# Gates of a top-2 MoE spread over hidden rows: a DMA round trip through HBM in place of one-hot matmuls

## What was changed

The gates are no longer cut into parts. They stay fp32, are turned by fp32 transposes, and `gates_out` copies them once, into the rows that `down` reads for the biases. From there a DMA writes the unit's eight rows (16 KB) to HBM, and four DMAs read them back, each filling 128 rows x 512 columns (256 KB) with two experts' gates repeated over 64 rows each. `gate` waits for the DMA of its block and reads SBUF alone. `turn_gates` of a unit moves ahead of both halves of `down`, the four PSUM banks 2 to 5 all go to `up`, and GpSimd builds neither the one-hot matrix nor a bf16 identity.

```diff
-    GR = 3 * E + 1
+    GR = E + 1
...
+        gwide = sb("gwide", [P, 2, NB, HT])
+        gates_row = nc.dram_tensor("gates_row", [U, E, HT], F32).ap()
...
+            def widen_gates(u):
+                sp.wait_ge(turn_read, turn_no("gates", u))
+                sp.dma_start(gates_row[u, :, :], gt[H:H + E, u % 2, NB, :]).then_inc(f_row, 16)
+                past(sp, f_g, NB * (u - 1))
+                sp.wait_ge(f_row, 16 * (u + 1))
+                for k in range(NB):
+                    sp.dma_start(gwide[:, u % 2, k, :],
+                                 gates_row[u, EB * k:EB * (k + 1), :].unsqueeze(1).to_broadcast([EB, H, HT]))\
+                      .then_inc(f_wide[u % 2][k], 16)
+
+            widen_gates(0)
             for u in range(U):
+                if u + 1 < U:
+                    widen_gates(u + 1)
                 h = B // 2 * (u % 2)
                 sp.wait_ge(f_out, u + 1)
...
-            pool.memset(identb[:, :], 0.0).then_inc(zeroed, 1)
-            pool.memset(pick[:, :, :], 0.0).then_inc(zeroed, 1)
...
-            for i in range(3):
-                if i:
-                    pool.wait_ge(picked, i)
-                pool.affine_select(out=pick[:, :, :], in_=pick[:, :, :], compare_op=ALU.not_equal, fill=1.0,
-                                   base=-E * i, pattern=[[-1, E], [0, H]], channel_multiplier=1)\
-                    .then_inc(picked, 1)
...
             def gates_out(u):
                 act.wait_ge(turned, turn_no("gates", u))
-                past(act, f_cf, NB * (u - 1))
-                act.copy(gT[:, u % 2, :], bank[0:GR, 0, :]).then_inc(f_gT, 1)
                 past(act, f_dn, u - 1)
                 act.copy(gt[H:KX, u % 2, NB, :], bank[0:GR, 0, :]).then_inc(turn_read, 1)
...
-                    mm = pe.matmul(bank[0:GR, 0, P * t:P * t + P], g3[:, u // 2 % 2, TH * (u % 2) + t, :],
-                                   identb[:, :], start=True, stop=True)
+                    mm = pe.transpose(bank[0:GR, 0, P * t:P * t + P], gval[:, u // 2 % 2, TH * (u % 2) + t, :],
+                                      ident[:, :])
...
-                past(pe, f_silu, j - 1)
-                pe.matmul(bank[0:m, 2 + j % 2, :], w1[:, P * k:P * k + m], xT2[:, u % 4, :],
+                past(pe, f_silu, j - 3)
+                pe.matmul(bank[0:m, 2 + j % 4, :], w1[:, P * k:P * k + m], xT2[:, u % 4, :],
...
+                turn_gates(u)
                 down(u - 1, range(TH // 2))
                 if u == UA - 2:
                     attn_out(UA + 1)
-                turn_gates(u)
                 down(u - 1, range(TH // 2, TH))
...
-                for k in range(NB):
-                    gates_up(u, k)
-                    if k + 2 < NK:
-                        up(u, k + 2)
+                for k in range(2, NK):
+                    up(u, k)
...
-                small(ALU.mult, gval, oh1[:, :, :], gact[:, :, :], r_val, v)
...
-                dve.tensor_copy(part[0], gval[:, :, :]).then_inc(r_hi, 1)
-                dve.wait_ge(r_hi, v)
-                small(ALU.subtract, grest, gval[:, :, :], part[0], r_rem, v)
-                dve.tensor_copy(part[1], grest[:, :, :]).then_inc(r_mid, 1)
-                dve.wait_ge(r_mid, v)
-                dve.tensor_tensor(part[2], grest[:, :, :], part[1], ALU.subtract).then_inc(r_cf, 1)
+                dve.tensor_tensor(gval[:, j % 2, :, 0:E], oh1[:, :, :], gact[:, :, :], ALU.mult)\
+                   .then_inc(r_cf, 1)
...
-                dve.wait_ge(f_cf, j + 1)
+                dve.wait_ge(f_wide[u % 2][k], 16 * (u // 2 + 1))
                 dve.wait_ge(f_silu, NK * u + k + 1)
-                dve.tensor_tensor(gt[:, u % 2, k, :], hs[:, k, :], bank[:, 4 + j % 2, :], ALU.mult)\
+                dve.tensor_tensor(gt[:, u % 2, k, :], hs[:, k, :], gwide[:, u % 2, k, :], ALU.mult)\
                    .then_inc(f_g, 1)
```

More of the change, by code:

```diff
@@ L77, in build @@
         ident = sb("ident", [P, P])
-        identb = sb("identb", [P, P], BF16)
         average = sb("average", [P, P])
-        pick = sb("pick", [GR, E, H], BF16)
         ramp = sb("ramp", [P, E])
@@ L150, in build @@
         oh2 = sb("oh2", [P, T, E])
-        gval = sb("gval", [P, T, E])
-        grest = sb("grest", [P, T, E])
+        gval = sb("gval", [P, 2, T, GR])
         lgu = sb("lgu", [P, T, E])
@@ L156, in build @@
         rest = sb("rest", [P, T, E])
-        g3 = sb("g3", [P, 2, T, GR], BF16)
-        gT = sb("gT", [GR, 2, HT], BF16)
+        gwide = sb("gwide", [P, 2, NB, HT])
+        gates_row = nc.dram_tensor("gates_row", [U, E, HT], F32).ap()
         hs = sb("hs", [P, NB, HT])
@@ L195, in build @@
         stored = sems("stored0 stored1")
-        zeroed, consts, consts2, picked, wxT_t, wxT_c, wcomb_p, wcomb_c, rwT_p, rwT_c, dwout_c, avg_p, cwout_c = \
-            sems("zeroed consts consts2 picked wxT_t wxT_c wcomb_p wcomb_c rwT_p rwT_c dwout_c avg_p cwout_c")
+        zeroed, consts, consts2, wxT_t, wxT_c, wcomb_p, wcomb_c, rwT_p, rwT_c, dwout_c, avg_p, cwout_c = \
+            sems("zeroed consts consts2 wxT_t wxT_c wcomb_p wcomb_c rwT_p rwT_c dwout_c avg_p cwout_c")
         aneg_c, aval_c, res_init = sems("aneg_c aval_c res_init")
@@ L218, in build @@
             sems("r_m1 r_eq1 r_w1 r_p1 r_oh1 r_rest r_m2 r_eq2 r_w2 r_p2 r_oh2 r_sel")
-        r_val, r_hi, r_rem, r_mid, r_cf = sems("r_val r_hi r_rem r_mid r_cf")
-        f_up, f_silu, f_gT, f_cf, f_g, f_dn, f_out = sems("f_up f_silu f_gT f_cf f_g f_dn f_out")
+        r_cf = sem("r_cf")
+        f_up, f_silu, f_g, f_dn, f_out = sems("f_up f_silu f_g f_dn f_out")
+        f_row = sem("f_row")
+        f_wide = [[sem(f"f_wide{h}_{k}") for k in range(NB)] for h in range(2)]
         waited = sem("waited")
@@ L324, in _ @@
             sp.dma_start(w2[0:H, NB, :], sW2).then_inc(ld_ffn2, 16)
-            for i in range(3):
-                sp.dma_start(w2[H + E * i:H + E * (i + 1), NB, :], rb2).then_inc(ld_ffn2, 16)
+            sp.dma_start(w2[H:H + E, NB, :], rb2).then_inc(ld_ffn2, 16)
             sp.dma_start(w2[KX - 1:KX, NB, :], sb2.rearrange("(a d) -> a d", a=1)).then_inc(ld_ffn2, 16)
+            def widen_gates(u):
[8 more added lines that the diff above has]
+            widen_gates(0)
             for u in range(U):
+                if u + 1 < U:
+                    widen_gates(u + 1)
                 h = B // 2 * (u % 2)
@@ L360, in inv_sqrt @@
                 pool.tensor_tensor(rs, rs, mhalf[:, 0:n], ALU.pow).then_inc(ready, 1)
-            pool.memset(identb[:, :], 0.0).then_inc(zeroed, 1)
-            pool.memset(pick[:, :, :], 0.0).then_inc(zeroed, 1)
-            pool.memset(g3[:, :, :, GR - 1:GR], 1.0).then_inc(consts2, 1)
+            pool.memset(gval[:, :, :, GR - 1:GR], 1.0).then_inc(consts2, 1)
             for e in range(E):
                 pool.memset(ramp[:, e:e + 1], float(E - e)).then_inc(consts2, 1)
[L368 to L371, removed]
-                if i:
-                    pool.wait_ge(picked, i)
-                pool.affine_select(out=pick[:, :, :], in_=pick[:, :, :], compare_op=ALU.not_equal, fill=1.0,
-                                   base=-E * i, pattern=[[-1, E], [0, H]], channel_multiplier=1)\
-                    .then_inc(picked, 1)
             pool.wait_ge(consts, 4)
@@ L712, in silu @@
                 act.wait_ge(f_up, NK * u + k + 1)
-                src = bank[:, 2 + (NK * u + k) % 2, :]
+                src = bank[:, 2 + (NK * u + k) % 4, :]
                 if k < NB:
@@ L982, in _ @@
             attn_out(4)
-            pe.wait_ge(consts2, 2 + E)
             turn_gates(0)
-            pe.wait_ge(picked, 3)
             pe.wait_ge(t_v, 5)
-            gates_up(0, 0)
             up(0, 2)
-            gates_up(0, 1)
             up(0, 3)
-            gates_up(0, 2)
             up(0, 4)
-            gates_up(0, 3)
             spread_C(3)
-            pe.wait_ge(ld_ffn2, 16 * (NB + 5))
+            pe.wait_ge(ld_ffn2, 16 * (NB + 3))
             for u in range(1, U):
@@ L1272, in settle @@
                 dve.wait_ge(r_act, v)
-                small(ALU.mult, gval, oh1[:, :, :], gact[:, :, :], r_val, v)
                 if j >= 2:
                     dve.wait_ge(turned, turn_no("gates", 2 * j - 3))
-                part = [g3[:, j % 2, :, E * i:E * (i + 1)] for i in range(3)]
-                dve.tensor_copy(part[0], gval[:, :, :]).then_inc(r_hi, 1)
-                dve.wait_ge(r_hi, v)
-                small(ALU.subtract, grest, gval[:, :, :], part[0], r_rem, v)
-                dve.tensor_copy(part[1], grest[:, :, :]).then_inc(r_mid, 1)
-                dve.wait_ge(r_mid, v)
-                dve.tensor_tensor(part[2], grest[:, :, :], part[1], ALU.subtract).then_inc(r_cf, 1)
+                dve.tensor_tensor(gval[:, j % 2, :, 0:E], oh1[:, :, :], gact[:, :, :], ALU.mult)\
+                   .then_inc(r_cf, 1)
             def gate(u, k):
-                j = NB * u + k
                 past(dve, f_dn, u - 1)
-                dve.wait_ge(f_cf, j + 1)
```

(3 more changed lines are left out.)

## The computation

```python
shared = silu(X @ sW1 + sb1) @ sW2 + sb2
logits = einsum('btd,ed->bte', X, routing_W) + expert_bias
activation = sqrt(softplus(logits))
top_vals, top_idx = top_k(activation, 2)
combine = sum(one_hot(top_idx, 8) * top_vals[..., None], axis=-2)
cf = combine.reshape(-1, 8)
hdn = silu(einsum('nd,edh->enh', Xf, rW1) + rb1[:, None, :])      # 8 experts, h = 64
y = einsum('enh,ehd->end', hdn, rW2) + rb2[:, None, :]
out = shared + einsum('ne,end->nd', cf, y)
```

## Where the time went without the edit

| what | before |
|---|---|
| median of 3 runs (lowest, highest) | 181.64 us (176.82, 183.44) |
| span of the profiled execution | 172.9 us |
| profiled span: TensorE busy / VectorE / ScalarE / GpSimd | 85% / 71% / 52% / 49% |
| share of TensorE in the chain that ended last | 68% |
| spread of the gates (L927), TensorE | 32 matmuls, 12.9 us in all |
| `up` (L918), TensorE | 80 matmul records, 47.0 us in all |
| `gate` (L1289), VectorE | 32 products, 681 ns each |
| mean granted TensorE clock | 0.910 |

### Profiler output for the unedited kernel

How to read it: one execution, slowest core, us unless ns; L and a number is a source line. 1 busy time by engine, 2 the same in 40 slices (tenths; PEclk the granted TensorE clock), 3 DMA queues, 4 the chain that set the end, 5 groups by cost and what they waited for, 6 DMA issues and landing times.

```text
span 172.9 us, 2595 instructions
## 1 busy us (share of the span) xinstructions
PE 146.3 (85%) x819; PEld 98.4 (57%) x819; DVE 123.0 (71%) x340; ACT 90.2 (52%) x144; POOL 84.8 (49%) x131
## 2 busy tenths in 40 slices
PE   0589512887994999999998599999999999999993
PEld 0356501777672258936871199639637927638473
DVE  1799998699649799992898999886772574240430
ACT  1443760976838447656935244367258639454220
POOL 8859995394392857498279809740400220000000
PEclk9999995589699569999999755999999999999999
DMA  4882000000000000020002000020020020020202
GB/s 128 244 226 62 21 0 0 9 0 0 4 0 0 0 0 0 4 63 0 4 0 61 0 0 0 0 61 4 0 63 2 4 61 0 0 61 4 61 0 61
DMA packets 12369, 5.21 MB, mean 30 GB/s; under 512 B 3234, under 2 KB 12355, under 8 KB 12355
## 3 DMA queue, kind: packets, MB, share of 16 engines
q1 hardware_dynamic: 11554, 4.88, 10.3%
q10 hardware_dynamic: 800, 0.16, 0.5%
HBM read 2.93 MB, written 2.10 MB: 29 GB/s over the span
## 4 chain that ended last, share of the span: by engine, by line
PE 68%; DVE 16%; POOL 6%; issue 5%; ACT 3%; POOLq 0%; DVEq 0%; ACTq 0%
PE bank L943 23%; PE bank L918 22%; PE bank L890 7%; PE bank L927 6%; PE bank L910 5%; DVE xn L1075 4%; DVE gprod L1135 3%; PE bank L781 3%; DVE st L1055 2%; DVE tsu L1127 1%; POOL fv L457 1%; PE bank L795 1%; POOL trs L360 1%; PE bank L810 1%; POOL pick L374 1%
## 5 line engine op out<-in xcount | busy, mean ns | idle before, releaser
L918 PE MATMUL bank<-xT,w 128*128 128x512 f32 (+1 forms) x80 | 47.0, 678 | 0.0
L943 PE MATMUL bank<-w,gt 128*128 128x128 f32 (+1 forms) x320 | 41.3, 287 | 0.0
L943 PEld LDWEIGHTS bank<-w,gt 128*128 128x128 f32 (+1 forms) x320 | 39.2, 200 | 2.4 <-issue 1.7
L716 ACT ACTIVATE hs<-bank,b 128x512 f32<-128x512 f32 x32 | 21.8, 687 | 25.3 <-PE bank L918 25.1
L1289 DVE TENSOR_TENSOR gt<-hs,bank 128x512 f32<-128x512 f32 x32 | 21.6, 681 | 8.2 <-PE bank L927 5.7
L358 POOL TENSOR_TENSOR rs<-mv,epsv 128x4 f32<-128x4 f32 x14 | 7.1, 504 | 20.2 <-DVE mv L1059 20.0
L918 PEld LDWEIGHTS bank<-xT,w 128*128 128x128 f32 (+1 forms) x80 | 12.0, 188 | 8.4 <-issue 7.5
L1075 DVE TENSOR_SCALAR xn<-ra,mv,rs 128x128 f32<-128x128 f32 x32 | 16.5, 581 | 0.2 <-POOL rs L360 0.2
L564 ACT COPY xT<-bank 128x512 f32<-128x512 f32 x14 | 8.2, 582 | 15.4 <-PE bank L781 15.4
L360 POOL TENSOR_TENSOR rs<-rs,mhalf 128x4 f32<-128x4 f32 x14 | 15.2, 1085 | 1.1
L927 PEld LDWEIGHTS bank<-gT,pick 25*128 25x128 bf16 x32 | 2.9, 91 | 21.7 <-issue 11.7
(11 more groups left out here) (127 smaller groups left out, 227.6 us busy)
## 6 DMA issues: line engine op xcount, KB each, us to landing
xa<-in_L_attn_x SPq DMA_DIRECT2D x16, 128.0 KB, 3.1
out<-yo SPq DMA_DIRECT2D x16, 128.0 KB, 1.9
w<-in_L_ffn_rW SPq DMA_DIRECT2D x1, 256.0 KB, 3.0
w<-in_L_ffn_rW SPq DMA_DIRECT2D x4, 64.0 KB
wout<-in_L_attn_W_out ACTq DMA_DIRECT2D x1, 64.0 KB, 3.2
bout<-in_L_attn_b_out SPq DMA_DIRECT2D x1, 64.0 KB, 3.5
w<-in_L_ffn_sW SPq DMA_DIRECT2D x2, 32.0 KB, 2.8
b<-in_L_ffn_rb SPq DMA_DIRECT2D x4, 0.5 KB, 2.1
```

What stands on the lines that cost most here:

```text
L716: act.activation(hs[:, k, :], src, ACT.Silu, bias=b1[:, k:k + 1]).then_inc(f_silu, 1)
L918: pe.matmul(bank[0:m, 2 + j % 2, :], w1[:, P * k:P * k + m], xT2[:, u % 4, :], start=True, stop=True).then_inc(f_up, 1)
L943: mm = pe.matmul(bank[:, down_bank(u, t), P * t:P * t + P], gt[0:rows, u % 2, k, P * t:P * t + P], w2[0:rows, k, :], start=(k == order[0]) ...
```

## Timing with the edit

The kernel now needs 71.6% more time.

The changed kernel takes 300.86 us (298.7 to 302.67) against 179.23 us of the kernel before: 1.716 times as long, 95% interval 1.702 to 1.731. The profiled span went from 172.9 to 297.8 us.

What follows compares the result with a forecast made beforehand. TensorE was taken to bound the kernel from about 99 us on. Gains of 1.1 us in units 3, 4, 6 and 1 at the start, less 3 (unit 5, end) and 0.5 (first units), made about -1 us: 180.7 us, range 175 to 187.

Steps and rivals of the forecast that it cites:

- The step that failed: Spread of the gates through HBM: 3.0 us for one 256 KB read, about 1 us more for each that follows.
- The term that the four blocks arrive 5 to 8 us after the copy of the gates: Each unit's wide gates: write of about 2 us plus four reads, blocks there about 5 to 8 us after the copy.
- The gains of the sum: Units 3, 4 and 6 gain about 1.1 us each, the start 1 us.
- three units bound by TensorE: Units 3, 4 and 6: removed spread matmuls count in full, a gain of about 1.1 us each.
- 1 us at the start: Start: GpSimd loses the one-hot matrix (2.23 us) and some memsets; first statistics limit the gain to about 1 us.
- The first units: First units lose about 0.5 us; in unit 0 VectorE stands some 3 us for the DMA, partly hidden by TensorE's spare time.
- unit 5, put at 2 us: Unit 5: copy waits behind ScalarE until 136.0 us, down starts near 147 us and not at 144.73; 2 us lost.
- the end, put at 2 us: Last unit: down waits about 2 us for its last blocks.
- unit 6, for which no loss was counted: Unit 6: counted among the units that gain about 1.1 us each.
- 3 us for unit 5 and the end: In the sum, unit 5 and the end together lose 3 us.
- The rival that was named: Write and reads take 3 us longer; every odd unit and the end stand still: about 187 us; slower was given 0.28.

## Looking back

### Why the prediction was wrong: reads that ran on two engines

**The main cause: two engines of sixteen.** The prediction was 180.7 us, no change that counts; measured were 300.9 against 179.2. A read of the change fills 128 rows with two experts' gates, 64 rows each, and its access pattern (the sizes and steps by which it walks memory) has the expert outermost, a dimension of 2. The DMA share, the mean busy share of the core's 16 DMA engines, was 0.13 over the first unit's reads, which is two engines of 16, and each 256 KB block took 5.27 us, so that a unit's four took some 21 us. VectorE waited 120.0 us for them in all, and the span grew by 124.9. With four reads of 256 KB again, of the same rows but with 64 outermost, the kernel took 199.0 us; with the slow shape, reading 128 different rows of an input, it took 300.3 in one run. So neither the repeated row nor the number of reads is the cause.

The Trainium skill's page "DMA: Bandwidth & Descriptors" states, in its section "Why a DMA increments its semaphore by 16 and not by 1", how many engines a DMA gets: the largest number up to 16 that divides the slowest dimension of both access patterns. For a dimension of 2 against 128 partitions that is two. This case's trace agrees, with a share of 0.13. That page of the Trainium skill also says that such a DMA, issued by SyncE, runs on the lowest-numbered engines; no run here shows which they were.

**The step that failed.** The prediction priced a block by a 256 KB weight load that landed in 3.0 us and by the load rate, about 1 us for each further block. That load has 128 rows outermost; a further block of the change took 5.27 us. The term that the four blocks arrive 5 to 8 us after the copy of the gates was 9 to 25 us in unit 0 (the copy ended at 54.1, products began at 63.2 and 79.0), and 32.7 us for the last block of unit 7. Bytes were compared, and the shape, which stood in the diff, was not.

**What followed from it.** What else was on the queue came late too: stores landed after 8.3 us, before after 1.9, and unit 7's 16 KB write took 8.1 us behind reads still in flight (1.4 us in unit 0). SyncE's issue of one read took up to 5.98 us, and is part of the chain; but issues of the same number and size took 0.6 us each when the reads had 64 rows outermost, so these long issues are an effect. TensorE, waiting, ran at a mean granted clock of 0.58 in unit 0's reads, close to its lower level of 1.2 GHz, while it was busy 3.2 of 19.8 us there; over the span the clock was 0.713, before 0.910, and a matmul of `down` took 344 ns, before 287.

**The gains of the sum.** The prediction set 1.1 us of gain in each of three units bound by TensorE and 1 us at the start, 4.3 us together. With the write and the reads left out, and the wide gates loaded once at the start, the kernel took 171.5 us, 0.962 of the kernel before, some 7 us less. The direction held; the term was too small, though this run frees all eight units of the gates and not three. At the start the first tile's normalisation stands at 9.58 us on the chain of the changed kernel and at 9.91 on that of the kernel before, so that gain was 0.3 us and not 1.

**The latency of a read that is well spread.** Here the estimate nearly held: with one read for each expert, so 64 rows outermost, the first product of unit 0 began 5.2 us after the copy, and the last of unit 7 8.8 us after it, against 5 to 8 predicted. But what that latency costs was set too low. That kernel took 194.4 us, 23 above the 171.5 with the write and the reads left out. The first units were put at 0.5 us; from unit 0's copy to unit 2's it took 40.3 us and not 30.1, which is 10.2 lost, and VectorE stood 9.6 us for the gates of units 0 and 1. VectorE runs in order there, and while it stands before a product (5.1 us before the first), the statistics and scans behind it, and through them the router of the next units, wait too. Against the same kernel without the write and the reads, unit 5, put at 2 us, lost 3.2 from its copy to unit 6's; the end, put at 2 us, lost 2.1 from unit 7's copy on; and unit 6, for which no loss was counted, lost 2.2. (The sum took 3 us for unit 5 and the end, where its own steps gave 2 each.) So with reads that are not confined to two engines the change was still slower by about 10%. Half as many reads, of twice the size, did not help (199.0): the first product of unit 5 then started 6.5 us after the write's issue and not 5.0, and the last of unit 7 some 9 us after it in both.

**The rival that was named.** The sentence on the other side, write and reads 3 us longer and so 187 us, had the right mechanism, engines standing still for the gates, at a fraction of its size. It also added up 3 us only twice (187 less 180.7), where its words name every odd unit, of which there are four.

### What to carry to other kernels

Read a DMA's access pattern from the outermost dimension before its bytes are priced: a broadcast of 2 rows to 64 partitions each ran at 50 GB/s, the same bytes with 64 outermost at 175 to 186 over a unit's reads. In a profile, a low DMA share while everything waits for a DMA is a sign of it: here 0.13, against 0.53 and 0.79. And a value that an in-order engine needs should not go through HBM just ahead of its use: even well spread, write and read took 5 to 9 us a unit, in place of 1.3 us of matmuls on the chain.

### What was unexpected of the hardware

Two engines moved 25 GB/s each (256 KB in 5.27 us). When the reads were spread and filled 64 partitions at a time, the mean rate of a busy engine was lower: 175 GB/s at a share of 0.53 are 21 GB/s for each, 186 at 0.79 are 15, and where half as many reads kept the share at 1.00, 231 GB/s are 14. That all engines are loaded does not explain this by itself. The kernel with the write and the reads left out loads 2 MB at its start, in blocks of 256 KB from 128 different rows into 128 partitions, and this is a stretch of those loads (us; busy us of PE, PEld, DVE, ACT and POOL; PEclk, DMA share, GB/s):

```profile
21.00:25.00 4.00, 1.89 (x9) 1.49 (x8) 3.93 (x5) 2.01 (x3) 4.00 (x3) 0.68 0.98 353
```

That is 22.5 GB/s for each engine, with nearly all of them busy. Whether the repeated row or the 64 partitions lower the rate is open; with two engines the repeated row cost nothing, as the step was 5.27 us with it and with 128 different rows.
